# x loaded once and turned on the chip, loads planned at another pace, last sums and stores per token tile

## What was changed

x is loaded once, as rows and first of all; four "turn" steps (two transposes each on the tensor engine, then evicted into a high and a low part) make the turned x for the first query projection. "small" shrinks to one partition, its zeroing memset and the wait of its load are gone, and its matmuls contract over one row. The planner's durations for loads are raised, those for the split context products and for a per-tile sum are set anew, filler matmuls are allowed from the first turn on, and LOADS, MOVED and NUDGE are replaced. The feed-forward sum "out" is made for each token tile, with a store for each.

```diff
-LOADS = ["x0", "wq0", "small", "ctx", "ck0", "ident", "x1", "cv0", "wo0", "fetch0", "cols", "w10", "w20", "fetch1", "norm1",
+LOADS = ["fetch0", "ident", "wq0", "small", "ctx", "ck0", "fetch1", "cv0", "wo0", "cols", "w10", "w20", "norm1",
...
-    "fetch": [("sp", 480), ("lat", 650), ("dma", 700), ("lat", 900)],
+    "fetch": [("sp", 480), ("lat", 650), ("dma", 950), ("lat", 900)],
...
-    "wload": [("sp", 480), ("lat", 650), ("dma", 690), ("lat", 900)],
+    "wload": [("sp", 480), ("lat", 650), ("dma", 950), ("lat", 900)],
...
-    "down": [("pe", 712)], "out": [("dve", 600)],
-    "store": [("sp", 480), ("lat", 650), ("dma", 730), ("lat", 1500)],
+    "down": [("pe", 712)], "out": [("dve", 340)],
+    "store": [("sp", 480), ("lat", 650), ("dma", 400), ("lat", 1500)],
...
-            seen = seen or s[0] in ("qflip", "cflip")
...
-            over = self.at["pe", s] + parts_of(s)[0][1]
+            over, seen = self.at["pe", s] + parts_of(s)[0][1], seen or s[0] == "turn"
...
-            ones, small = sb("ones", [P, PIECE], c=c), sb("small", [P, len(SMALL), D], c=c)
+            ones, small = sb("ones", [P, PIECE], c=c), sb("small", [1, len(SMALL), D], c=c)
...
-        turned = [loaded(f"turned{h}", [P, KT, TH]) for h in range(HALVES)]
-        W["x0"], W["x1"] = turned
+        turned = [hi_lo(f"turned{h}", [P, KT, TH]) for h in range(HALVES)]
...
-                    if name == "small":
-                        sp.wait_ge(own["small"], 1)
...
-                return mm(out, ones[:, 0:P], small[:, SMALL.index(name), :], True, stop)
+                return mm(out, ones[0:1, 0:P], small[:, SMALL.index(name), :], True, stop)
...
+                    else:
+                        pe.wait_ge(x_loaded[h], 16)
+                        pe.wait_ge(const_loaded["ident"], 16)
+                        src = layer_in(0)[:, tokens_of(h, i), :]
...
-                    if l:
-                        pe.wait_ge(*end_of("dve", ("turn", "x", l, h, i)))
-                    else:
-                        weights(f"x{h}")
+                    pe.wait_ge(*end_of("dve", ("turn", "x", l, h, i)))
...
-            nc.vector.memset(small[:], 0.0).then_inc(own["small"], 1)
...
-                    into = half_tiles(stream[2], h)
-                    last = nc.vector.tensor_tensor(into, bank_of(("down", l, h, 0))[:].rearrange("p (a n) -> p a n", a=2), into,
-                                                   ALU.add)
+                    into = stream[2][:, tokens_of(h, i), :]
+                    last = nc.vector.tensor_tensor(into, bank_of(("down", l, h, 0))[:, i * D:(i + 1) * D], into, ALU.add)
```

More of the change, by code:

```diff
@@ L46 @@
 WEIGHTS = {
-    "x0": (KT, D), "wq0": (KT, D), "x1": (KT, D), "wo0": (KT, D), "w10": (KT, FF), "w20": (FC, D),
+    "wq0": (KT, D), "wo0": (KT, D), "w10": (KT, FF), "w20": (FC, D),
     "wq1": (KT, D), "wk1": (KT, D), "wv1": (KT, D), "wo1": (KT, D),
@@ L72 @@
     "const": [("sp", 480), ("lat", 650), ("dma", 180), ("lat", 900)],
-    "fetch": [("sp", 480), ("lat", 650), ("dma", 700), ("lat", 900)],
+    "fetch": [("sp", 480), ("lat", 650), ("dma", 950), ("lat", 900)],
     "clear_pads": [("pool", 3000)], "clear_vals": [("pool", 500)], "mask": [("pool", 700)],
-    "ckeys": [("pe", 1300), ("dve", 340)],
+    "ckeys": [("pe", 1500), ("dve", 340)],
     "csine": [("pool", 700)], "crope": [("dve", 340)], "cadd": [("dve", 340)],
     "cflip": [("pe", 250), ("dve", 340)],
-    "cvals": [("pe", 1300), ("dve", 500)], "spread": [("pe", 860), ("act", 480)],
-    "wload": [("sp", 480), ("lat", 650), ("dma", 690), ("lat", 900)],
+    "cvals": [("pe", 1500), ("dve", 500)], "spread": [("pe", 1100), ("act", 480)],
+    "wload": [("sp", 480), ("lat", 650), ("dma", 950), ("lat", 900)],
     "wsplit": [("act", 550), ("pool", 1230)],
@@ L100 @@
     "hid": [("dve", 200), ("pool", 690)],
-    "down": [("pe", 712)], "out": [("dve", 600)],
-    "store": [("sp", 480), ("lat", 650), ("dma", 730), ("lat", 1500)],
-}
-CONST_TIME = {"small": 500, "ident": 350, "ctx": 430, "ck0": 720, "ck1": 720, "cv0": 720, "cv1": 720, "rows_late": 2300,
-              "norm1": 750, "norm2": 750, "norm3": 750, "behind": 350}
+    "down": [("pe", 712)], "out": [("dve", 340)],
+    "store": [("sp", 480), ("lat", 650), ("dma", 400), ("lat", 1500)],
+}
+CONST_TIME = {"small": 300, "ident": 400, "ctx": 600, "ck0": 950, "ck1": 950, "cv0": 950, "cv1": 950, "rows_late": 2800,
+              "norm1": 950, "norm2": 950, "norm3": 950, "behind": 350}
 PEAK_TIME = {128: 223, 256: 432, 384: 650, 512: 858}
@@ L110 @@
 OTHERS = {
-    ("ckeys", "act"): [("pe", 1300), ("act", 260)],
+    ("ckeys", "act"): [("pe", 1500), ("act", 260)],
     ("qflip", "dve"): [("pe", 436), ("dve", 600)], ("kflip", "dve"): [("pe", 436), ("dve", 600)],
@@ L123 @@
 MOVED = {
-    ("base", 0, 0): "dve", ("cflip", 0): "act", ("ckeys", 2): "act", ("clear_vals", 1): "dve",
+    ("base", 0, 0): "dve", ("base", 1, 1): "dve", ("cflip", 2): "act", ("ckeys", 0): "act", ("clear_vals", 0): "dve",
     ("clear_vals", 2): "dve", ("cweighed", 0, 0, 1): "dve", ("cweighed", 0, 1, 0): "dve",
-    ("cweighed", 2, 0, 0): "dve", ("cweighed", 2, 0, 1): "dve", ("cweighed", 2, 1, 1): "dve", ("fbase", 0, 1): "dve",
-    ("fbase", 2, 0): "dve", ("fbase", 2, 1): "dve", ("hid", 0, 0, 0): "dve", ("hid", 0, 0, 1): "dve",
@@ L128 @@
-    ("hid", 0, 0, 3): "dve", ("hid", 0, 0, 6): "dve", ("hid", 0, 0, 7): "dve", ("hid", 0, 1, 0): "dve",
+    ("cweighed", 0, 1, 1): "dve", ("cweighed", 2, 1, 1): "dve", ("fbase", 0, 1): "dve", ("fbase", 2, 0): "dve",
+    ("hid", 0, 0, 4): "dve", ("hid", 0, 0, 5): "dve", ("hid", 0, 0, 7): "dve", ("hid", 0, 1, 0): "dve",
     ("hid", 0, 1, 1): "dve", ("hid", 0, 1, 2): "dve", ("hid", 0, 1, 4): "dve", ("hid", 0, 1, 5): "dve",
-    ("hid", 0, 1, 7): "dve", ("hid", 2, 0, 0): "dve", ("hid", 2, 0, 1): "dve", ("hid", 2, 0, 2): "dve",
@@ L131 @@
[L131 to L135, removed]
@@ L136 @@
-    ("ropeadd", 2, 1, 0): "pool", ("sine", 1, 0, 1): "dve", ("up", 0, 0, 2): "act", ("up", 0, 0, 3): "act",
[4 rows of a table removed]
[L141 to L144, removed]
@@ L145 @@
-    ("wsplit", "x1", 0): "dve",
+    ("hid", 0, 1, 6): "dve", ("hid", 2, 0, 3): "dve", ("hid", 2, 0, 4): "dve", ("hid", 2, 0, 5): "dve",
+    ("hid", 2, 0, 6): "dve", ("hid", 2, 1, 0): "dve", ("hid", 2, 1, 4): "dve", ("hid", 2, 1, 7): "dve",
+    ("kflip", 1, 1, 0): "dve", ("qflip", 0, 0, 0): "dve", ("qflip", 0, 1, 1): "dve", ("qflip", 1, 1, 1): "dve",
+    ("qflip", 2, 1, 0): "dve", ("rope", 1, 0, 1): "pool", ("rope", 1, 1, 1): "pool", ("rope", 2, 0, 0): "pool",
+    ("rope", 2, 1, 0): "pool", ("rope", 2, 1, 1): "pool", ("ropeadd", 1, 0, 0): "pool", ("ropeadd", 1, 0, 1): "pool",
@@ L146 @@
+    ("ropeadd", 1, 1, 1): "pool", ("ropeadd", 2, 0, 0): "pool", ("ropeadd", 2, 0, 1): "pool",
+    ("ropeadd", 2, 1, 0): "pool", ("sine", 1, 0, 0): "dve", ("sine", 1, 0, 1): "dve", ("sine", 1, 1, 1): "dve",
+    ("sine", 2, 1, 1): "dve", ("up", 0, 0, 2): "act", ("up", 0, 0, 5): "act", ("up", 0, 1, 0): "act",
[3 rows of a table added]
+    ("up", 2, 1, 4): "act", ("up", 2, 1, 6): "act", ("weighed", 1, 0): "dve", ("wsplit", "w10", 0): "dve",
+    ("wsplit", "w10", 1): "dve", ("wsplit", "wq0", 0): "dve",
 }
@@ L162 @@
 NUDGE = {
[L163 to L182, removed]
@@ L183 @@
-    ("tokens", 1, 0, 0): -11458, ("tokens", 1, 0, 1): -13842, ("tokens", 1, 1, 0): 27537,
[8 rows of a table removed]
-    ("values", 1): 36896, ("wload", "w10", 0): -69761, ("wload", "w10", 2): 3004, ("wload", "w10", 3): 19910,
[4 rows of a table removed]
+    ("center", 2, 1, 1): 50623, ("cmax", 0, 0, 0, 1): 52682, ("cmax", 0, 0, 0, 2): 17347, ("cmax", 0, 0, 0, 3): 43033,
+    ("cmax", 0, 1, 0, 1): 48355, ("cmax", 0, 1, 0, 2): 44178, ("cmax", 0, 1, 0, 3): 48274,
+    ("cmax", 2, 0, 1, 0): 47230, ("cmax", 2, 0, 1, 2): 46800, ("cmax", 2, 0, 1, 3): 29334, ("const", "ck1"): -4161,
@@ new lines @@
+    ("const", "cols"): 36842, ("const", "ctx_sin"): 24465, ("const", "cv0"): -58320, ("const", "ident"): 67746,
+    ("const", "norm1"): -44889, ("const", "norm2"): -19519, ("const", "rope_cos"): 10265,
+    ("const", "rope_sin"): 25252, ("const", "rows_late"): -45139, ("const", "small"): 44093,
+    ("cpeak", 0, 1, 0): 17502, ("cpeak", 0, 1, 1): 37744, ("cpeak", 2, 0, 0): -58246, ("cvals", 2): -95803,
+    ("dexp", 0, 1, 0, 0): -9883, ("dexp", 0, 1, 0, 2): -18652, ("dexp", 0, 2, 0, 2): -17296,
@@ new lines @@
+    ("dexp", 0, 3, 0, 0): -95990, ("down", 0, 0, 2): -29789, ("down", 0, 0, 3): -90606, ("down", 0, 0, 6): -29772,
+    ("down", 0, 1, 0): 22895, ("down", 0, 1, 2): -27365, ("down", 0, 1, 3): 17391, ("down", 0, 1, 4): 24566,
+    ("down", 0, 1, 7): -11539, ("down", 2, 0, 7): -64588, ("down", 2, 1, 3): -25400, ("down", 2, 1, 4): -7699,
+    ("fetch", 0): 72972, ("fetch", 1): 60910, ("heads", 0, 0, 1): -74196, ("heads", 0, 1, 1): -64916,
+    ("heads", 1, 0, 0): -43270, ("heads", 2, 0, 1): -57239, ("hid", 0, 1, 6): 38590, ("hid", 2, 0, 3): -73735,
@@ new lines @@
```

(60 more changed lines are left out.)

## The program it belongs to

```python
# layer 0 (16 heads of 16)
q = x @ Wq + bq;  k = inp @ Wk + bk;  v = inp @ Wv + bv
x = x + softmax(q k^T / sqrt(16)) v @ Wo + bo
x = x + gelu(x @ W1 + b1) @ W2 + b2              # 256 -> 1024 -> 256
# layer 1
h = ln(x);  x = x + attn(rope(h @ sa_wq), rope(h @ sa_wk), h @ sa_wv, causal) @ sa_wo + sa_bo
h = ln(x);  x = x + attn(rope(h @ ca_wq), rope(y @ ca_wk), y @ ca_wv) @ ca_wo + ca_bo
return x + gelu(ln(x) @ fc1_w + fc1_b) @ fc2_w + fc2_b
```

## The kernel as it stood

| what | value |
|---|---|
| time, median of 3 runs | 195.99 us (195.33 to 196.5) |
| profiled execution | 196.63 us, its span 194.9 us on the slowest core |
| spans of the 8 cores | 192.1 to 194.9 us |
| tensor engine busy (PE) | 176.9 us, 91% |
| VectorE (DVE) / ScalarE (ACT) / GpSimd (POOL) busy | 136.6 / 91.1 / 76.6 us |
| moved by DMA | 11.26 MB, most of it before 35 us |

### Its profile

One profiled execution on the slowest core, in us unless ns is written; L12 is line 12 of the kernel. 1 busy time (PEld: TensorE's weight loads), 2 busy tenths in 40 slices (PEclk: granted clock), 3 DMA queues, 4 the chain that ended last, 5 costly groups with the idle time before them and its releaser, 6 DMA issues.

```text
span 194.9 us, 4847 instructions; the slowest of 8 cores (192.1 to 194.9 us)
## 1 busy us (share of the span) xinstructions
PE 176.9 (91%) x1922; PEld 142.4 (73%) x1922; DVE 136.6 (70%) x388; ACT 91.1 (47%) x197; POOL 76.6 (39%) x107
## 2 busy tenths in 40 slices
PE   6679998599999999888999899999998999999993
PEld 3268874378999997566854664566876777999992
DVE  6227965866627787989988886964795797776421
ACT  2333762828453334870483476285214316733550
POOL 6005874202135395853793033084654202131130
PEclk9969999879999999999999999999999999999999
DMA  0999994000000008701300000000000000000101
GB/s 6 196 309 295 294 310 147 2 3 0 3 2 0 0 5 214 215 3 57 108 3 0 3 0 3 2 3 0 3 0 3 0 3 2 3 2 0 57 0 54
DMA packets 7160, 11.26 MB, mean 58 GB/s; under 512 B 1377, under 2 KB 2785, under 8 KB 7138
## 3 DMA queue, kind: packets, MB, share of 16 engines
q1 hardware_dynamic: 7138, 10.96, 19.1%
HBM read 10.43 MB, written 0.52 MB: 56 GB/s over the span
## 4 chain that ended last, share of the span: by engine, by line
PE 55%; DVE 13%; SPq 10%; DMA 8%; issue 5%; ACT 5%; POOL 2%; POOLq 0%; DVEq 0%
PE bank L844 49%; SPq L606 10%; DMA up_w_whole<-in_w 6%; DVE masked L1414 4%; PE bank L937 2%; DMA down_w_whole<-in_w 2%; ACT probs L1176 2%; PE bank L1084 2%; PE bank L987 2%; DVE tops L1401 1%; DVE up_w_lo L1270 1%; ACT down_w_hi L1127 1%; DVE small L1209 1%; DVE hid_lo L1471 1%; DVE out_t L1430 1%
## 5 line engine op out<-in xcount | busy, mean ns | idle before, releaser
L1414 DVE CUSTOM_DVE_ANT_0 masked<-bank,mask 128x128 f32<-128x128 f32 (+3 forms) x64 | 27.8, 483 | 3.3 <-PE bank L844 2.8
L1176 ACT ACTIVATE probs<-bank 128x384 f32<-128x384 f32 (+1 forms) x48 | 21.5, 541 | 17.1 <-PE bank L844 17.1
L1200 ACT ACTIVATE gelu<-bank,cols 128x256 f32<-128x256 f32 x32 | 15.2, 475 | 24.6 <-PE bank L844 24.6
L1594 POOL TENSOR_SCALAR_AFFINE_SELECT probs<-probs 128x256 f32<-128x256 f32 x32 | 14.3, 468 | 17.9 <-ACT probs L1176 17.9
L1589 POOL TENSOR_TENSOR hid_lo<-gelu,hid_hi 128x256 fp32r<-128x256 f32 x11 | 8.1, 737 | 31.2 <-DVE hid_hi L1465 25.1
L844 PE MATMUL bank<-down_w_hi,hid_hi 128*128 128x256 f32 x64 | 18.6, 290 | 0.2 <-DVE hid_lo L1471 0.2
L1471 DVE TENSOR_TENSOR hid_lo<-gelu,hid_hi 128x256 fp32r<-128x256 f32 x21 | 11.1, 530 | 10.6 <-ACT hid_hi L1200 10.3
L844 PE MATMUL bank<-turned_hi,up_w_hi 128*128 128x256 f32 x64 | 18.3, 285 | 0.0
L844 PE MATMUL bank<-turned_lo,up_w_hi 128*128 128x256 f32 x64 | 18.1, 283 | 0.0
L844 PE MATMUL bank<-turned_hi,up_w_lo 128*128 128x256 f32 x64 | 18.1, 282 | 0.0
L844 PE MATMUL bank<-down_w_hi,hid_lo 128*128 128x256 f32 x64 | 18.0, 282 | 0.0
(11 more groups left out here) (158 smaller groups left out, 469.6 us busy)
## 6 DMA issues: line engine op xcount, KB each, us to landing
up_w_whole<-in_w SPq DMA_DIRECT2D x8, 256.0 KB, 5.6
down_w_whole<-in_w SPq DMA_DIRECT2D x8, 256.0 KB, 5.8
rows_bc<-in_rows SPq DMA_DIRECT2D x1, 896.0 KB, 10.5
norm_rows<-in_norm SPq DMA_DIRECT2D x3, 256.0 KB, 7.4
wq_whole<-in_wq SPq DMA_DIRECT2D x2, 256.0 KB, 5.1
turned_whole<-in_x SPq DMA_DIRECT2D x2, 256.0 KB, 5.0
ctx_ck<-in_ck SPq DMA_DIRECT2D x2, 256.0 KB, 6.9
stream<-in_x SPq DMA_DIRECT2D x2, 256.0 KB, 9.3
```

The source lines that it names most:

```text
L1176: last = nc.scalar.activation(probs[unit("probs", step)][:, 0:width], banks_of(("score", h, g, b))[j][:, 0:width], ACT.Exp, scale=SCALE)
L1200: last = nc.scalar.activation(into[:], src[:, 0:TH], ACT.Gelu_apprx_tanh, bias=col("b11" if l else "b10", c))
L1414: last = nc.vector.tensor_tensor_reduce(masked[:, n % 2, 0:n_keys], banks_of(("peak", h, g, i))[j][:, 0:n_keys], mask[:, 512 - n_keys:], 1 ...
L1594: last = nc.gpsimd.affine_select(out=t, in_=t, compare_op=ALU.is_ge, fill=0.0, base=0, pattern=[[0, 2], [1, P]], channel_multiplier=-1)
```

## A guess before measuring

The prediction took the kernel's head to be bound by its loads. From 196.0 us it took 3.5 for the head, 0.35 for the end and 0.3 for the clock, giving 191.8 us, range 188.5 to 195.2 us.

## Measured

Slower: a run takes 3.1% more time than it did.

The change made the kernel slower: 202.11 us median (200.97 to 203.16) against 196.25 us before (195.33 to 199.25), ratio 1.0308 with a 95% interval of 1.0166 to 1.0449. Seven of the eight cores of the profiled execution (200.97 us) are nevertheless faster than any core was before (192.1 to 194.9 us).

The account below looks back on a forecast made before the run.

Parts of the forecast that it names:

- The change drops that memset and puts a load without a wait first: At the queue's start: dropping the 1.56 us memset lets loading start about 2.4 us earlier.
- strongest rival: New order and split shares open waits of 5 us or more, or needed weight comes later: 198 us; chance slower 0.11.
- Loads bind the head, and starting them 2.4 us earlier is kept: Head: bound by its loads; gains there should be kept, as the tensor engine is busy 34.62 of 35 us behind it.
- 10.86 us of waiting for a piece of the up-projection's weight: Head, sign of load binding: the chain waits 10.86 us for a first up-projection weight piece, until 34.2 us.
- 3.5 us in all from the head: Head: of 4.2 us saved by earlier loading and dropped copies of x, 3.5 us reach the path.
- That gain is kept behind the head: From 40 to 75 us: tensor engine busy 34.62 of 35 us, so what the loads gain should be kept.
- Nothing for the middle: Middle, laid out anew by the same planner: counted as nothing, may move a microsecond or two either way.
- 0.3 us from a clock of 0.79 between 35 and 40 us: From 35 to 40 us: engine busy 3.47 of 5 us; the new plan may take back some tenths, 0.3 us counted.
- 0.35 us at the end: After the last matmul: two sums with own stores replace one 0.69 us sum, freeing about 0.35 us.

## Looking back

### Why the prediction was wrong

The prediction was 191.8 us, in a range of 188.5 to 195.2 us; measured were 202.11 us.

The main cause of the slower time is the bias matmuls that contract over one row instead of 128. With them, TensorE's clock falls from 2.4 to 1.2 GHz at about 10 us on some cores and stays there until as late as 34 us, though the engine is busy without a gap. With the 128 rows put back into the changed kernel (and the memset that fills 127 of them with zeroes) it took 191.47 us, 0.9707 of the 197.37 us of the kernel before beside it, where the changed kernel took 1.0308 of the kernel before: 202.11 us, 10.6 us more. With the one row alone put into the kernel before it took 212.86 us for 197.37 us, ratio 1.0802. Why the clock falls on some cores and not on others stays open.

The step that failed is "The change drops that memset and puts a load without a wait first": it counted what the memset cost and not what it was for. The memset let the bias be added by a matmul over 128 rows; without it the matmul has one row. The prediction gave no term to that, and it expected the clock to give back some tenths (0.3 us in its sum), where the slowest core lost 11.4 us to one at full clock. Its strongest rival, waits of 5 us or more from the new order and a time of 198 us, named another mechanism.

Step by step:

- Loads bind the head, and starting them 2.4 us earlier is kept: right. The first load is issued at 3.35 us before and at 0.79 us after, 2.6 us earlier. With all loads held back until the memset ends (128 rows in both), the time was 193.35 us instead of 191.47 us, so this term is 1.9 us by the times, and 2.8 us by the ratios to the kernel before on each chip. As evidence for it the prediction took 10.86 us of waiting for a piece of the up-projection's weight; that is the time from the issue of the transfer to its landing, and from 20 to 25 us of it the tensor engine was busy 5.00 of 5 us. The waits for data that bound the head stood earlier, as the next point says.
- 3.5 us in all from the head: mis-sized, it was more. Between two cores at full clock (0.999 before, 1.000 after), the first up-projection starts at 43.57 us before and at 38.00 us after, 5.6 us earlier. The waits of the tensor engine for data in that head (3.1 us for the context's key weight, 1.4 us for the identity, 0.7 us for the value weight on that core before) are gone after. How much of it is the bytes saved and how much the new order was not separated.
- That gain is kept behind the head: right. The last product of the down-projection on those cores starts at 189.72 us before and 184.19 us after, 5.5 us earlier, and the spans are 193.3 and 187.8 us.
- Nothing for the middle: right, by the same numbers, 5.6 us at its start and 5.5 us at its end.
- 0.3 us from a clock of 0.79 between 35 and 40 us: with 128 rows no core is under 1.00 there in the profiled execution; before, it was one core of eight. With one row, what the clock took hides it.
- 0.35 us at the end: about right. From the start of the last sum (of the two-tile one before, of the last per-tile one after) to the end of the span the slowest core needs 194.9 - 191.59 = 3.3 us before and 199.2 - 196.19 = 3.0 us after.
- The sum of all that, 191.8 us, is 0.3 us from the 191.47 us of the changed kernel with 128 rows, and this is partly luck. That kernel ran beside 197.37 us for the kernel before, where the prediction started from 196.0 us: by ratio it gained 2.9%, the prediction 191.8 / 196.0, or 2.1%. The term of the head was too small, and the kernel before, 1.4 us slower in that round, made up for it.

The page "TensorE: Matmul & The Clock Gate" of the Trainium skill, Part 1, says that "the default state is throttled, and activity releases the throttle", and judges activity by how busy the engine has been. The fall after the first wait for data agrees with it: in the kernel before, the clock dropped to 0.50 on a core that had done no matmul from 8 to 10 us. The rest differs: in that kernel with one-row bias matmuls the engine was busy 10.00 of 10 us from 30 to 40 us and stayed at 0.50, and in the changed kernel the clock fell on a core that had been busy 4.78 of the 5 us before, while it held on one that had been busy 4.79. The measurement decides: the clock does not follow the busy share in the profile alone.

### What to carry to other kernels

Before a matmul is cut to the few rows that hold data, ask what that does to the clock: here the zero rows cost the tensor engine no time, and they kept it at full speed in a head with waits and thin work around them. Read the clock line and all cores' spans before any chain of waits: an engine at 100% busy may be one at half speed, and with a metric of the slowest of eight cores a fall that hits a part of them sets the time: it did in all five executions of the changed kernel. When a change removes a preparation step, price what the step prepared, not only the step.

### What the runs showed of the hardware

- The clock can stay at 1.2 GHz under a tensor engine without gaps: in the kernel before with one-row bias matmuls it did so on one core from 14 to 40 us at a busy share of 100%, and came back there at 52 us. With the same matmuls over 128 rows, 127 of them zero, it came back on that core at about 16 us. Whether it is the rows of the product or those of the weight load that count was not separated; both go from 128 to 1.
- How long a core stays at 1.2 GHz differs from core to core and from execution to execution of one program: from one to six of eight cores have a mean clock under 0.95 in an execution of the changed kernel. With all its loads started 2.6 us later (one core then busy 3.10 us from 5 to 10 us, for 4.78 us) it was 23 of 32 cores instead of 20 of 40, and that difference may be chance.
- At full clock, too, the one-row form is no gain. From the start of a bias matmul to the start of the second product behind it passed 12.92 - 12.07 = 0.85 us with one row and 12.84 - 12.28 = 0.56 us with 128, in the same place of the same order, and cores at a clock of 0.998 or more span 187.3 to 188.0 us with one row and 185.4 to 187.6 us with 128. The spans alone don't settle it, as they are from two rounds, and such cores of the kernel before span 193.3 to 193.9 us in the one and 191.8 to 193.3 us in the other. The 0.85 and 0.56 us are read in the timelines of the changed kernel, core 5:

```profile
12.07 0.69 PE L837 MATMUL bank<-small,ones 1*128 1x256 f32 x2
12.70 0.39 PE L837 MATMUL bank<-wq_hi,turned_hi 128*128 128x256 f32 x1
12.92 0.28 PE L837 MATMUL bank<-wq_lo,turned_hi 128*128 128x256 f32 x1
```

and of the changed kernel with 128 rows, core 1:

```profile
12.28 0.60 PE L839 MATMUL bank<-small,ones 128*128 128x256 f32 x2
12.53 0.47 PE L839 MATMUL bank<-wq_hi,turned_hi 128*128 128x256 f32 x1
12.84 0.28 PE L839 MATMUL bank<-wq_lo,turned_hi 128*128 128x256 f32 x1
```

The product behind the bias matmul starts 0.63 us after it with one row and 0.25 us with 128. The same page of the Trainium skill, section "Why this matters for your kernels", has a single matmul of 32 rows take the time of one of 128. The records here agree that fewer rows save nothing.
